# Front stage of a four-layer transformer kernel: Gram-Schmidt in place on the columns still to come, other setup work between its steps, weight splits moved one stage on

**Trace summary.** One profiled execution on the slowest core, in us unless ns is written; L12 is line 12 of the kernel. 1 busy time (PEld: TensorE's weight loads), 2 busy tenths in 40 slices (PEclk: granted clock), 3 DMA queues, 4 the chain that ended last, 5 costly groups with the idle time before them and its releaser, 6 DMA issues. The chain is left out here.

```text
span 4520.4 us, 102857 instructions
## 1 busy us (share of the span) xinstructions
PE 4185.6 (93%) x36474; PEld 3338.4 (74%) x36474; DVE 2916.5 (65%) x5906; ACT 2186.7 (48%) x3131; POOL 2526.2 (56%) x1000
## 2 busy tenths in 40 slices
PE   4687996999999999999999999769999999999997
PEld 1344885888888887888878887557777788787886
DVE  5554334999999998999989997644444343334333
ACT  4322113888888887888878887321111111111111
POOL 2033004999999999999999997640000034126312
PEclk9687997999999999999999999889999999999999
DMA  7444558999999999999999996750001012012100
GB/s 244 139 167 177 218 209 275 335 332 333 336 341 335 340 334 322 335 327 349 326 317 334 341 322 222 250 166 29 28 28 56 28 61 75 29 45 83 63 28 28
DMA packets 336620, 938.70 MB, mean 208 GB/s; under 512 B 43410, under 2 KB 141714, under 8 KB 266836
## 3 DMA queue, kind: packets, MB, share of 16 engines
q1 hardware_dynamic: 326884, 904.50, 58.6%
q0 software_dynamic: 9584, 32.25, 2.4%
HBM read 808.70 MB, written 127.93 MB: 207 GB/s over the span
## 5 line engine op out<-in xcount | busy, mean ns | idle before, releaser
L903 POOL TENSOR_TENSOR unit<-unit,mask 128x1920 f32<-128x1920 f32 x512 | 1962.0, 3883 | 414.9 <-DMA unit<-in_bias 332.2
L1060 DVE CUSTOM_DVE_ANT_0 unit<-score_ps,unit 128x1024 f32<-128x1024 f32 x1024 | 1247.8, 1219 | 157.1 <-PE score_ps L924 101.1
L1001 ACT ACTIVATE unit<-unit,neg_max 128x2048 f32<-128x2048 f32 x512 | 1027.8, 2007 | 19.8 <-DVE neg_max L1075 19.8
L939 PE MATMUL turn_ps<-eye,unit 128*128 128x128 f32 x8192 | 999.9, 276 | 0.9 <-ACT unit L1001 0.6
L939 PEld LDWEIGHTS turn_ps<-eye,unit 128*128 128x128 f32 x8192 | 913.3, 142 | 106.5 <-DVE probs_t L1082 31.3
L1008 ACT COPY probs_t<-turn_ps 128x512 f32<-128x512 f32 x1280 | 719.9, 584 | 367.0 <-PE turn_ps L939 367.0
L1557 PE MATMUL ff_fp<-ff_ht,w 128*128 128x512 f32 x3072 | 770.3, 400 | 37.2 <-DVE ff_ht L1664 17.1
L1569 PE MATMUL ff_acc<-w,ff_hid 128*128 128x512 f32 x3072 | 758.9, 396 | 0.0
L1557 PEld LDWEIGHTS ff_fp<-ff_ht,w 128*128 128x128 f32 x3072 | 578.0, 189 | 183.0 <-issue 24.8
L1569 PEld LDWEIGHTS ff_acc<-w,ff_hid 128*128 128x128 f32 x3072 | 577.5, 188 | 140.3
L924 PE MATMUL score_ps<-k_stack,q_stack 128*128 128x512 f32 x2048 | 621.2, 424 | 54.4 <-DVE part_max L1060 24.2
(11 more groups left out here) (201 smaller groups left out, 3273.9 us busy)
## 6 DMA issues: line engine op xcount, KB each, us to landing
unit<-in_bias SPq DMA_DIRECT2D x512, 1024.0 KB, 8.9
mask<-mask_dram SPq DMA_DIRECT2D x128, 512.0 KB, 7.1
q_stack<-q_dram SPq DMA_DIRECT2D x512, 64.0 KB, 4.7
k_stack<-k_dram SPq DMA_DIRECT2D x128, 256.0 KB, 8.0
mask_dram<-mask_bf SPq DMA_DIRECT2D x32, 512.0 KB, 3.6
x2t<-x2t_dram SPq DMA_DIRECT2D x16, 1024.0 KB, 7.8
q_dram<-qk_parts SPq DMA_DIRECT2D x32, 512.0 KB, 2.8
k_dram<-qk_parts SPq DMA_DIRECT2D x32, 512.0 KB, 2.7
```

Of the source, the lines that this page charges most:

```text
L903: nc.gpsimd.tensor_tensor(unit[u][:, 0:POOLED], unit[u][:, 0:POOLED], mask[r % 2][:, 0:POOLED], ALU.add).then_inc(unit_masked, 1)
L939: last = nc.tensor.transpose(at[:, kk * P:(kk + 1) * P], src[:, keys], keep.eye[:])
L1001: nc.scalar.activation(unit[u][:], unit[u][:], ACT.Exp, bias=neg_max[:, u:u + 1], accum_out=total[:, t, h:h + 1]).then_inc(exp_done, 1)
L1060: nc.vector.tensor_tensor_reduce(out=unit[u][:, cols], in0=score_ps[half][:], in1=unit[u][:, cols], scale=1.0, scalar=LOWEST, op0=ALU.add, ...
```

**Starting point.**

- time, median of 3: 4524.55 us (4510.57 to 4528.7)
- the profiled execution's own time: 4522.06 us
- its span: 4520.4 us
- busy: TensorE, VectorE, ScalarE, GpSimd: 4185.6, 2916.5, 2186.7, 2526.2 us
- HBM read, written: 808.70 MB, 127.93 MB

**Task.**

```python
def gram_schmidt(X):                        # X: 512 x 32, done for U and for V
    Q = X
    for i in range(32):
        q = Q[:, i]
        q = q / (jnp.linalg.norm(q) + 1e-8)
        Q = Q.at[:, i].set(q)
        coeffs = q @ Q[:, i + 1:]
        Q = Q.at[:, i + 1:].add(-jnp.outer(q, coeffs))
    return Q
# layer 0: x (2 x 2048 x 512)
basis = U_o @ V_o.T
base_act = sigmoid(relu(x.mean(axis=1) @ gate_w1.T + gate_b1) @ gate_w2.T + gate_b2)
strength = base_act * sigmoid(safety_score)
x = x + strength * ((x @ basis @ basis.T[:, :32]) @ resp_w.T + resp_b + safety_bias)
# layer 1: each group of four features is rotated by cos/sin of theta and phi
# layer 2: emb = silu(sin_emb(timestep)) @ W_ada + b_ada;  x = LayerNorm(x) * (1 + scale) + shift
#          q, k, v = x @ Wq, x @ Wk, x @ Wv; attention with a bias and a mask (2048 x 2048 per sample); MLP
# layer 3: an expert MLP with LayerNorm
```

**Patch.**

- The basis is orthogonalised in place. Step n works on the columns n to 31 only, and the 32 steps are written out, not looped. The masking multiply of the coefficients is gone.
- The other work of VectorE (angles, rotation matrices, the response matrix, the sums of the gate) is placed in pieces between the dot products of a step and the wait for its norm. The matmuls with W_ada are placed between the steps on TensorE. The sine and the sigmoids stand at steps 10 and 11 on ScalarE, where the mask cast is left out, so two of the casts come after the last step.
- SyncE first loads U and V, then x (four buffers instead of two) and the mask. The small loads go through GpSimd's queue.
- The row form of scale and shift is no longer computed by 16 wide matmuls. The column form is transposed, stored to DRAM, and loaded back broadcast to all partitions.
- The four weight splits of GpSimd move to `embed`, between its groups.

```diff
-        basis = [keep.basis, sb("basis_odd", [P, C, 2, R])]
-        norm2_mask = sb("step_mask", [P, 64])
+        basis = keep.basis
...
+                for w, src in enumerate((i.U, i.V)):
+                    sp.dma_start(basis[:, :, w, :], src.rearrange("(c p) r -> p c r", p=P)).then_inc(basis_loaded, 16)
+                for at in range(2):
+                    x_load(at)
+                    mask_load(at)
+                for at in range(2, XB):
+                    x_load(at)
+                for at in range(TILES):
+                    if at + XB < TILES:
+                        sp.wait_ge(mean_tiles, at + 1)
+                        x_load(at + XB)
+                    mask_store(at)
+                    if at + 2 < TILES:
+                        mask_load(at + 2)
...
-                for n, src in enumerate((i.Wq, i.Wk, i.Wv, i.Wo)):
-                    high, low = (keep.w_hi[:, n], keep.w_lo[:, n]) if n < 3 else (wo_part[0][:], wo_part[1][:])
-                    if n:
-                        pool.wait_ge(w_low, n)
-                    pool.dma_start(wraw[:], src.rearrange("(c p) n -> p c n", p=P)).then_inc(w_loaded, 16)
-                    pool.wait_ge(w_loaded, 16 * (n + 1))
-                    nc.gpsimd.tensor_copy(high, wraw[:]).then_inc(w_split, 1)
-                    pool.wait_ge(w_split, n + 1)
-                    nc.gpsimd.tensor_tensor(low, wraw[:], high.bitcast(F32), ALU.subtract).then_inc(w_low, 1)
...
+                for dst, src in angle_loads:
+                    pool.dma_start(dst, src, allow_slow_non_contiguous=True).then_inc(angles_loaded, 16)
+                pool.dma_start(w_ada[:], i.W_ada.rearrange("(c p) n -> p c n", p=P)).then_inc(w_loaded, 16)
+                for dst, src in loads:
+                    pool.dma_start(dst, src, allow_slow_non_contiguous=True).then_inc(small_loaded, 16)
+                pool.wait_ge(ada_taken, 1)
+                for b in range(B):
+                    pool.dma_start(scr.ada[b].rearrange("(f p) -> f p", p=P), ada_t[:, b * P:(b + 1) * P]).then_inc(ada_stored, 16)
+                pool.wait_ge(ada_stored, 16 * B)
+                for b in range(B):
+                    pool.dma_start(keep.ada_row[:, b].rearrange("p h n -> p (h n)"), bc(scr.ada[b], 2 * D)).then_inc(ada_loaded, 16)
+                pool.wait_ge(ada_loaded, 16 * B)
...
-                        chain(nc.vector.tensor_tensor(prods[:], src[:], src[:, :, :, 0:1].to_broadcast([P, C, 2, R]), ALU.mult))
-                        chain(nc.vector.tensor_tensor(prods[:, 0:2], prods[:, 0:2], prods[:, 2:4], ALU.add))
-                        nc.vector.tensor_tensor(dots[:], prods[:, 0], prods[:, 1], ALU.add).then_inc(basis_ready, 1)
-
-                        dve.wait_ge(nrm_ready, it * 2 + n + 1)
-                        chain(nc.vector.tensor_scalar(rr[:], nrm[:, n], 1e-8, None, ALU.add))
-                        chain(nc.vector.reciprocal(rr[:], rr[:]))
-                        chain(nc.vector.tensor_tensor(
-                            coef[:], coef_ps[n][:, :, 1:R],
-                            norm2_mask[:, ds(it * 2 + n + 1, R - 1)].unsqueeze(1).to_broadcast([P, 2, R - 1]), ALU.mult))
-                        chain(nc.vector.tensor_tensor(coef2[:], coef[:], rr[:].unsqueeze(2).to_broadcast([P, 2, R - 1]), ALU.mult))
-
-                        chain(nc.vector.tensor_tensor(dst[:, :, :, R - 1:R], src[:, :, :, 0:1],
-                                                      rr[:].unsqueeze(1).unsqueeze(3).to_broadcast([P, C, 2, 1]), ALU.mult))
-                        chain(nc.vector.tensor_tensor(
-                            outer_p[:], dst[:, :, :, R - 1:R].to_broadcast([P, C, 2, R - 1]),
-                            coef2[:].unsqueeze(1).to_broadcast([P, C, 2, R - 1]), ALU.mult))
-                        chain(nc.vector.tensor_tensor(dst[:, :, :, 0:R - 1], src[:, :, :, 1:R], outer_p[:], ALU.subtract))
...
+                def beside(step):
+
+                    if step == 4:
+                        multiply_angles()
+                    if step == 5:
+                        place_angles()
+                    if step == 6:
+                        whole_turns()
...
+                    if step == 12:
+                        embed_step()
+                    if 13 <= step < 17:
+                        rotation(step - 13)
...
+                    if step in (18, 19):
+                        for turn in rotation_of(keep.eye, eye_s, eye_c, keep.rot[:, step - 18], P, step - 18):
+                            link(turn())
+                    if step == 20:
+                        dve.wait_ge(respt_ready, C)
+                        link(nc.vector.tensor_copy(resp33[0:R, :], row_ps[0][0:R, :]))
+                    if step == 21:
+                        dve.wait_ge(small_loaded, 16 * len(loads))
+                        link(nc.vector.tensor_tensor(resp33[R:R + 1, :], resp_row[R:R + 1, :], safety_row[R:R + 1, :], ALU.add))
+                        link(nc.vector.tensor_scalar(keep.bq[:], keep.bq[:], DH ** -0.5, None, ALU.mult))
+                    if step == 22:
+                        swap(resp33, resp33s)
+                    if 23 <= step < 29:
+                        b, nth = (step - 23) // 3, (step - 23) % 3
+                        link(rotation_of(resp33, resp33s, rtmp, resp_rot[b][:], R + 1, b)[nth]())
+                    if step == 29:
+                        add_ada()
+                    if step == 30:
+                        pooled(0)
+                    if step == 31:
+                        dve.wait_ge(ada_turned, B)
+                        nc.vector.tensor_copy(ada_t[:], row_ps[1][0:2 * C, 0:B * P]).then_inc(ada_taken, 1)
...
+                for step in range(R):
+                    n, left, later = step % 2, slice(step, R), slice(step + 1, R)
+                    many, rest = R - step, R - step - 1
+                    link(nc.vector.tensor_tensor(prods[:, :, :, left], basis[:, :, :, left], basis[:, :, :, step:step + 1].to_broadcast([P, C, 2, many]), ALU.mult))
+                    link(nc.vector.tensor_tensor(prods[:, 0:2, :, left], prods[:, 0:2, :, left], prods[:, 2:4, :, left], ALU.add))
+                    nc.vector.tensor_tensor(dots[:, :, left], prods[:, 0, :, left], prods[:, 1, :, left], ALU.add).then_inc(dots_ready, 1)
+                    beside(step)
+                    dve.wait_ge(nrm_ready, step + 1)
+                    link(nc.vector.tensor_scalar(rr[:], nrm[:, n], 1e-8, None, ALU.add))
+                    link(nc.vector.reciprocal(rr[:], rr[:]))
+                    if rest:
+                        link(nc.vector.tensor_tensor(coef[:, :, later], coef_ps[n][:, :, later], rr[:].unsqueeze(2).to_broadcast([P, 2, rest]), ALU.mult))
+                    link(nc.vector.tensor_tensor(basis[:, :, :, step:step + 1], basis[:, :, :, step:step + 1],
+                                                 rr[:].unsqueeze(1).unsqueeze(3).to_broadcast([P, C, 2, 1]), ALU.mult))
+                    if rest:
+                        link(nc.vector.tensor_tensor(
+                            outer_p[:, :, :, later], basis[:, :, :, step:step + 1].to_broadcast([P, C, 2, rest]),
+                            coef[:, :, later].unsqueeze(1).to_broadcast([P, C, 2, rest]), ALU.mult))
+                        link(nc.vector.tensor_tensor(basis[:, :, :, later], basis[:, :, :, later], outer_p[:, :, :, later], ALU.subtract))
+                dve.sem_inc(basis_final, 1)
...
+                pooled(1)
                 link(nc.vector.tensor_scalar(h1r[:], h1[:], gate_b1[:], 0.0, ALU.add, ALU.max))
                 nc.vector.tensor_scalar(h1[:], h1r[:], gate_w2[:], None, ALU.mult).then_inc(h1_ready, 1)
+                dve.wait_ge(m_ready, 1)
+                nc.vector.tensor_copy(m_t[:], coef_ps[1][0:R, 0, 0:R]).then_inc(m_taken, 1)
                 dve.wait_ge(gate_ready, 2)
                 link(nc.vector.tensor_tensor(strength[:], base_act[:], mod[:], ALU.mult))
-
-
-                dve.wait_ge(ada_ps_ready, 1)
-                link(nc.vector.tensor_tensor(keep.ada[:], ada_ps[:], b_ada_t[:].unsqueeze(2).to_broadcast([P, 2 * C, B]), ALU.add))
-                link(nc.vector.tensor_scalar(keep.ada[:, 0:C], keep.ada[:, 0:C], 1.0, None, ALU.add))
                 for b in range(B):
-                    for half in range(2):
-                        n = 2 * b + half
-                        dve.wait_ge(row_ready, n + 1)
-                        nc.vector.scalar_tensor_tensor(keep.ada_row[:, b, half], row_ps[n % 2][:], 1.0 - half,
-                                                       b_ada_bc[:, half * D:(half + 1) * D], ALU.add, ALU.add).then_inc(row_taken, 1)
-
-                dve.wait_ge(vtv_ready, 1)
-                nc.vector.tensor_copy(vtv[:], small_ps[0:R, 0:R]).then_inc(vtv_taken, 1)
-                dve.wait_ge(respt_ready, C)
-                nc.vector.tensor_copy(resp_t[:], row_ps[0][0:R, :]).then_inc(respt_taken, 1)
-                dve.wait_ge(a1_ready, 1)
```

(213 more changed lines are left out.)

153 lines of the change are left out of this document (68 added, 85 removed).

**Outcome.** Change in run time: -1.6%.

| | before | changed |
|---|---|---|
| time, median | 4526.62 us (4510.57 to 4530.72) | 4448.61 us (4433.68 to 4453.36) |
| ratio, 95% interval | | 0.9836 (0.9811 to 0.986) |
| span of the profiled execution | 4520.4 us | 4432.0 us |
| first pass, to the first x load of the embedding | 228.86 us | 132.46 us |
| embedding, to the first load of the projection | 199.4 us | 217.5 us |

The medians differ by 78.0 us. At the start of the projection the two traces differ by 428.27 - 349.95 = 78.3 us. The spans of the two profiled executions differ by 88.4 us. The 10 us more arise behind the start of the projection, where the code is the same: from there to the end it took 4092 us in the kernel before and 4082 us in the changed one. The spread of the runs is as wide.

A forecast was written before the change was run, and what follows sets the result against it. The first pass, alone between barriers, passes its savings on one for one: 18 + 35 + 38 = 91 us, less about 8 us in the embedding, net -83 us. Predicted 4441 us, range 4418 to 4464.

The forecast's parts named there:

- The start: Start of the first pass: orthogonalisation waits for U and V alone, 6 us allowed instead of 24.4, saving 18 us.
- The steps: The 32 orthogonalisation steps in the first pass: 3.7 us each, 118 us together instead of 152.6, saving 35 us.
- Behind the steps: Setup work after the orthogonalisation in the first pass: some 13 of 50.7 us remain, saving 38 us.
- The embedding: The four weight splits moved into the embedding cost VectorE and GpSimd about 8 us again.
- The other side: Steps wait for streams, placed pieces lengthen them to 4.8 us, splits stall every embedding group: near 4530 us, slower 0.01.

**Why the prediction was right, and which term it mis-sized.**

**The main cause.** The kernel got 78 us faster because its first pass, alone between barriers, took 132.5 us where it took 228.9, and the embedding gave 18.1 us of these 96.4 us back, as the two profiled executions show. The prediction said 91 and 8. Its mechanisms held, and its net 83 us came within 5 us of the measured 78 partly by luck: it was 5.4 us too low on the gain and 10.1 us too low on the loss, and these errors offset each other in part.

**The start: 18 us forecast, 20.0 measured.** It let the orthogonalisation wait for U and V alone, and allowed 6 us; it began at 4.4 us. The loads put behind may not have been free: a mask tile asked for while W_ada (2 MB) and the small loads were on their way came late, and the fourth step waited 7.2 us for the norm behind it. No run moved these loads, so that they caused it is not shown. That hole lies in the steps' term.

**The steps: 35 us forecast, 39.8 measured.** The forecast was 3.7 us a step, an estimate of 3.4 for VectorE's chain and a margin for the mask and x streams, whose DMA engines would be near full. The average was 112.9 / 32 = 3.53 us, with the DMA engines 92 to 99% busy from 80 to 120 us, and mostly 3.0 to 3.6 us a step. With the full width put back in all but the subtraction, and still no loop and no masking multiply, the first pass was 9.3 us longer, so the narrowing is worth about a quarter of this term. That build's later steps took 3.7 us where the loop took 4.30. The 0.6 us a step, or 19 us, are put down to the loop, the masking multiply and the narrower subtraction; no run separates them. The old steps took 152.6 - 16 x 8.59 = 15.2 us more than 16 steady pairs, and the weight splits stood in them: beside their subtractions two VectorE instructions took 4.47 and 4.49 us. Less the hole of 6 us in the fourth step, the parts come to 37.5 us of the 39.8.

**Behind the steps: 38 us forecast, 36.6 measured.** The forecast left 13 us there, and 15.2 remained. With all placed work put behind the steps again the pass was 16.4 us longer, and the 32 steps took as long as with it (110.3 against 110.6 us): the pieces fit into waits, as the prediction had it. The 16.3 us of wide matmuls that made scale and shift as rows are gone; the way through DRAM that replaces them overlaps the last products and mask tiles. The two sum to 32.7 us of the 36.6; the second was not tested by itself.

**The embedding: 8 us forecast, 18.1 measured. This is the term that was mis-sized.** The prediction took 8 us for four splits, "a few microseconds" from VectorE for each. Its own row, an add of 4.47 us, pointed higher: the same add takes 0.29 us undisturbed. VectorE lost 5.7 us to each of the three splits that fall into its work (17.0 us in all; the first falls into its idle time), and the loss passed down a chain. The timeline of the group that begins at 282 us, in the build with full-width steps, whose embedding has the same code:

```profile
283.92 4.55 POOL L601 TENSOR_TENSOR wo_part<-wraw,wo_part 128x2048 fp32r<-128x2048 f32 x1
284.15 4.87 DVE L703 TENSOR_TENSOR tl<-t,th 128x512 fp32r<-128x512 f32 x1
...
289.11 0.78 ACT L673 ACTIVATE t<-hp,ada 128x512 f32<-128x512 f32 x1 [6.15 <-DVE tl L703]
...
289.79 0.56 ACT L685 COPY y<-yp 32x512 f32<-32x512 f32 x1
```

The subtraction that takes 0.69 us undisturbed takes 4.87 beside GpSimd's. ScalarE waits 6.15 us for it and so copies y late, and TensorE, which multiplies with y next, has nothing to do meanwhile. One group earlier the same pause shows on TensorE:

```profile
258.12 2.07 PE L655 MATMUL x1p<-g_rot,y 33*128 33x512 f32 x2 [6.41 <-ACT y L685]
260.12 2.07 PE L657 MATMUL x1p<-rot,xt 128*128 128x128 f32 x8
```

After 6.41 us of idling the matmuls took 2.07 us; in the changed kernel's first group, whose split fell into VectorE's idle time, the same forms took 1.12 and 1.16 us. That is TensorE at 1.2 GHz instead of 2.4 for all four tiles; the granted clock reads 0.50:

```profile
258.12:274.00 15.88, 15.88 (x40) 9.19 (x41) 5.07 (x12) 0.88 (x3) 4.19 (x4) 0.50 0.53 197
```

But the group before it, which has no split, falls to the low clock as well, one tile later and with no pause ahead of its matmuls above 0.67 us:

```profile
228.38 1.12 PE L655 MATMUL x1p<-g_rot,y 33*128 33x512 f32 x2 [0.67 <-ACT y L685]
229.43 1.16 PE L657 MATMUL x1p<-rot,xt 128*128 128x128 f32 x8
230.52 1.40 PE L655 MATMUL x1p<-g_rot,y 33*128 33x512 f32 x2
231.85 2.07 PE L657 MATMUL x1p<-rot,xt 128*128 128x128 f32 x8
```

These two groups as a whole, without and with a split:

```profile
226.12:250.34 24.22, 22.78 (x82) 13.40 (x81) 13.06 (x24) 6.71 (x14) 11.27 (x9) 0.72 0.50 173
250.34:282.62 32.28, 24.95 (x82) 14.09 (x81) 19.11 (x25) 6.72 (x14) 17.94 (x12) 0.68 0.46 163
```

With the split the group is 8.1 us longer, while VectorE is stretched by 6.1. The pause gives 6.41 - 0.67 = 5.7 us of that. From the first matmul with y to the next transposes it is 15.9 us instead of 13.4, so the clock that fell earlier gives 2.5. Where each split was done twice, such a group took no longer, although VectorE was busy 24.9 us of it:

```profile
246.81:279.06 32.25, 24.38 (x81) 13.77 (x80) 24.88 (x25) 6.72 (x14) 24.72 (x14) 0.68 0.48 163
```

TensorE's matmuls at the low clock were running meanwhile (the matmul with y started at 254.6 us, before the second round of the split had ended), and the second round hid behind them. So the cost of a split in such a group is the pause that it opens, and less so the clock that falls earlier.

How much it comes to depends on the clock around it: the same embedding code took 217.5, 228.1 and 228.0 us in three builds, one execution of each. In the changed kernel's profile one group ran with the clock granted in full:

```profile
216.77:237.13 20.36, 17.86 (x83) 9.31 (x81) 14.48 (x25) 7.04 (x14) 11.64 (x9) 1.00 0.59 206
```

The same group of the two other builds took 24.2 us, and the next, which has a split, 32.3 us where it took 26.2 here. Why that group kept the clock was not settled. This profile is of the changed kernel's fastest execution, 14 us or more below the three others, so their embedding may well have taken 228 us too, and the term then been 28.6 us and not 18.1. No profile of them shows it.

The Trainium skill, page "SBUF — State Buffer", section "SBUF: two separate sides", says that VectorE and GpSimd share one pair of ports under an exclusive lock which the loser waits out for a whole instruction, and that it concerns VectorE operations with two SBUF inputs or in a two-port mode. The trace agrees: with the splits back in the first pass, a small multiply with two SBUF operands took 4.10 us and not 0.17 beside the 4.49 us subtraction of GpSimd, and one with an operand in PSUM took 0.21. The Trainium skill, page "TensorE: Matmul & The Clock Gate", section "What's actually happening", says that the clock follows how busy TensorE has lately been, with full speed as the state that has to be earned. The 2.07 us matmuls behind the 6.41 us pause agree with it. The fall in the group without a split, with no pause above 0.67 us just before it, is not explained by any run here.

**Was the move of the splits worth anything?** With them put back into the first pass it took 24.9 us more and the embedding 16.3 us less; with an embedding of 228 us the two sides would be about even (24.9 against 26.8). The medians, 4442.35 and 4448.61 us with overlapping ranges, show no gain from it either. The gain of the whole change doesn't rest on this part.

**The other side.** The prediction's way to a slower kernel, near 4530 us, had steps of 4.8 us and stalls in every group of the embedding. No step came near it except the fourth, with 9.9 us; the longest of the others took 3.9. The stalls came in three groups of eight. Its 4530 us also doesn't follow from its terms: steps of 4.8 us instead of 3.7 add 35 us to its 4441, and no price was put on the stalls that would have to add the other 54.

**What to carry to other kernels.**

A pass that stands alone between barriers pays back every microsecond taken off its chain, and small work placed into the waits of a serial chain cost nothing here that could be seen: 16.4 us saved with steps of the same length. Work of GpSimd is not off the path merely because GpSimd is idle: here its casts (1.9 us) and subtractions (4.5 us) on whole weights held up single VectorE instructions until they ended. Lay such work where VectorE idles, and price it by what waits behind VectorE: a pause of TensorE of 6.4 us, and the clock after it. When loads are moved away from the start, ask which stream they will meet: here a mask tile asked for beside W_ada's 2 MB and the small loads came late, and one step waited 7 us. Last, a profile is one execution: when a term rests on it, see where its time lies among the others.

**What the runs showed of the hardware that wasn't expected.**

- GpSimd's subtraction of 128x2048 elements (4.5 us) held up one VectorE instruction of 8 elements a partition for 4.10 us, and its cast of the same size (1.9 us) one of 2 elements for 1.90 us. A multiply that read PSUM took 0.21 us beside the same subtraction.
- With the W_ada matmuls behind the steps, the granted clock read 1.00 from 60 to 149 us; with them between the steps it read 0.57 from 60 to 90 and 0.50 from 90 to 132 us, though TensorE was then busier (27.7 of the 30 us from 60 us on, against 23.4). The two matmuls of the mean took 2.05 us in either build, which is what two 512-column matmuls took in the embedding at the clock that read 0.50 (2.07 us, against 1.12 at 1.00). So the granted clock of this stretch can't be taken for the speed at which they ran, and its higher reading gave no time back. Why is open.
- A group with the splits doubled took as long (32.25 us) as one with a single split (32.28 us), with 5.8 us more of VectorE time in it.
- In a group without a split TensorE's matmuls went from 1.12 to 2.07 us within two tiles, with no pause above 0.67 us ahead of them.
